# A graph attention kernel: reciprocals spread through DRAM, the gate's c product in three rounded passes, and another timetable

## What was changed

The reciprocals are no longer made wide before they are turned. TensorE turns a 128x16 tile in one transpose, ScalarE copies 16x128 to SBUF, one DMA writes it to DRAM, and another reads it back with each row repeated for 32 partitions. The last half of the last graph goes the old way. ScalarE rounds c to c_hi, and VectorE or GpSimd makes c_lo, both in the stage tile; the c half of the gate's product then has three rounded passes, and its weights are split as the others. y_out shares the memory of th. The heads 4 to 7 are packed in another order, head 7 and 6 earlier than before. VectorE takes 11 instead of 9 of the 32 copies of turned probabilities. The other ticks and the PSUM banks are set anew.

```diff
-AT_PACK = (-22, -16, -10, -4, 31, 38, 50, 44)
-AT_TURN_RECIP = (102, 155)
-AT_NORMALISE = (105, 174)
-AT_RECIP = (92, 140)
-AT_COPY_RECIP = (100, 153)
-AT_GATE_C = (188, 201, 211, 218)
-BY_VECTOR = (1, 2, 4, 6, 9, 16, 19, 20, 26)
...
+AT_PACK = (-20, -14, -8, -2, 33, 25, 4, 11)
+AT_TURN_RECIP = (77, 144)
+AT_GATE_C = (194, 204, 207, 212)
+AT_SEND_RECIP = (84, 150)
+AT_SPREAD_RECIP = (90, 160)
+AT_NORMALISE = (116, 176)
+AT_C_HI = (160, 181)
+AT_C_LO = (173, 192)
+AT_RECIP = (72, 136)
+AT_COPY_RECIP = (75, 140)
+BY_VECTOR = (0, 1, 5, 6, 7, 10, 15, 17, 19, 20, 22)
+C_LO_BY_POOL = (0,)
...
+        c_hi = stage[:, 0:2]
+        c_lo = stage[:, 2:4]
...
+        y_out = th[:].rearrange("p k (t i) -> p (k t) i", t=2)
         diff = sb("diff", [P, KT, N])
         summ = sb("summ", [P, KT, N])
-        y_out = sb("y_out", [P, NT, H])
-        w_hi = sb("w_hi", [P, 4, KT, H], F32R)
-        w_lo = sb("w_lo", [P, 4, KT, H], F32R)
-        w_gc = sb("w_gc", [P, KT, H])
+        w_hi = sb("w_hi", [P, 5, KT, H], F32R)
+        w_lo = sb("w_lo", [P, 5, KT, H], F32R)
...
+        rec_t = sb("rec_t", [HPH * NT, 2, P])
+        rec_d = nc.dram_tensor("rec_d", (2, HPH, NT, P), F32, kind="Internal").ap()
...
+            def send_recip(g, half):
+                sp.wait_ge(rec_copied, 2 * g + half + 1)
+                wait(sp, rec_in, 16 * (2 * g + half))
+                sp.dma_start(rec_d[half].rearrange("j t q -> (j t) q"), rec_t[:, half]).then_inc(rec_out, 16)
+
+            def spread_recip(g, half):
+                sp.wait_ge(rec_out, 16 * (2 * g + half + 1))
+                wait(sp, c_done, 2 * g + half)
+                sp.dma_start(recip_b[:], rec_d[half].rearrange("j t q -> j (t q)").unsqueeze(1)
+                             .to_broadcast([HPH, DK, N])).then_inc(rec_in, 16)
...
-            keep_going(5)
...
-                    keep_going(16)
+                    keep_going(17)
...
             def turn_recip(g, half):
-                pe.wait_ge(rec_wide, 2 * g + half + 1)
+                if (g, half) == (B - 1, 1):
+                    pe.wait_ge(rec_wide, 1)
+                else:
+                    pe.wait_ge(rec_done, 2 * g + half + 1)
                 if g == B - 1 and half == 1:
...
-                for qt in range(NT):
-                    last = turn(rows_bank(g, half)[:, qt * P:qt * P + P],
-                                s_wide[:, qt].rearrange("p j d -> p (j d)"), ident[:])
-                last.then_inc(rec_rows, 1)
+                if (g, half) == (B - 1, 1):
+                    for qt in range(NT):
+                        last = turn(rows_bank(g, half)[:, qt * P:qt * P + P],
+                                    s_wide[:, qt].rearrange("p j d -> p (j d)"), ident[:])
+                    last.then_inc(rec_rows, 1)
+                else:
+                    rec = s_rec[:, half * HPH:half * HPH + HPH].rearrange("p j t -> p (j t)")
+                    turn(misc[BANK_ROWS[half]][0:HPH * NT, 0:P], rec, ident[:]).then_inc(rec_rows, 1)
 
...
-                    keep_going(14)
+                    keep_going(23)
...
-                pe.wait_ge(c_done, 2 * g + kt + 1)
-                last = mm(gate_bank(g, oh)[:], w_gc[:, kt, oh * P:oh * P + P], c_t[:, kt],
-                          start=False, stop=(kt == KT - 1))
+                pe.wait_ge(c_lo_done[kt], g + 1)
+                if g == 0 and n == 0:
+                    pe.wait_ge(w_lo_done, 5)
+                cols = slice(oh * P, oh * P + P)
+                pairs = [(w[:, 4, kt, cols], a[:, kt]) for w, a in ((w_hi, c_hi), (w_lo, c_hi), (w_hi, c_lo))]
+                last = split_mm(gate_bank(g, oh)[:], pairs, start=False, stop=(kt == KT - 1))
...
+                if g == 0 and kt == 1:
+                    keep_going(5)
...
-                dve.wait_ge(rec_copied, 2 * g + half + 1)
+                if (g, half) == (B - 1, 1):
+                    dve.wait_ge(rec_copied, 2 * B)
+                else:
+                    dve.wait_ge(rec_in, 16 * (2 * g + half + 1))
...
+            def split_c_lo(g, half):
+                dve.wait_ge(c_hi_done, 2 * g + half + 1)
+                vec.tensor_tensor(c_lo[:, half], c_t[:, half], c_hi[:, half].bitcast(F32), ALU.subtract).then_inc(c_lo_done[half], 1)
...
+                wait(dve, rec_rows, 2 * (g - 1) + half + 1)
                 vec.reciprocal(s_rec[:, hs], s_val[:, hs]).then_inc(rec_done, 1)
-                dve.wait_ge(rec_done, 2 * g + half + 1)
-                wait(dve, rec_rows, 2 * g + half)
-                vec.tensor_copy(s_wide[:], s_rec[:, hs].rearrange("p j t -> p t j").unsqueeze(3)
-                                .to_broadcast([P, NT, HPH, DK])).then_inc(rec_wide, 1)
+                if (g, half) == (B - 1, 1):
+                    dve.wait_ge(rec_done, 2 * B)
+                    vec.tensor_copy(s_wide[:], s_rec[:, hs].rearrange("p j t -> p t j").unsqueeze(3)
+                                    .to_broadcast([P, NT, HPH, DK])).then_inc(rec_wide, 1)
...
             def copy_recip(g, half):
                 act.wait_ge(rec_rows, 2 * g + half + 1)
-                wait(act, c_done, 2 * g + half)
-                nc.scalar.copy(recip_b[:], rows_bank(g, half)[:]).then_inc(rec_copied, 1)
+                if (g, half) == (B - 1, 1):
+                    act.wait_ge(c_done, 2 * g + half)
+                    nc.scalar.copy(recip_b[:], rows_bank(g, half)[:]).then_inc(rec_copied, 1)
+                else:
+                    wait(act, rec_out, 16 * (2 * (g - 1) + half + 1))
+                    nc.scalar.copy(rec_t[:, half], misc[BANK_ROWS[half]][0:HPH * NT, 0:P]).then_inc(rec_copied, 1)
...
             def tanh(g, oh):
                 act.wait_ge(gate_mm, 2 * g + oh + 1)
-                wait(act, u_done, g)
+                wait(act, stored, 16 * g)
...
+            def split_c_hi(g, half):
+                act.wait_ge(c_done, 2 * g + half + 1)
+
+                act.wait_ge(s_mm, U * min(g + 1, B - 1) + Q - 1)
+                nc.scalar.copy(c_hi[:, half], c_t[:, half]).then_inc(c_hi_done, 1)
...
```

More of the change, by code:

```diff
@@ L30 @@
 AT_COPY = tuple(4 * u + 12 for u in range(32))
-AT_LOAD_X = (-324,)
-AT_LOAD_ADJ = (-221,)
-AT_PACK = (-22, -16, -10, -4, 31, 38, 50, 44)
-AT_STORE = (286,)
-AT_ATTEND_V = (54, 55, 55, 55, 104, 104, 104, 104, 125, 125, 127, 127, 140, 140, 140, 140)
-AT_TURN_F2 = (-172,)
-AT_TURN_RECIP = (102, 155)
[L38 to L41, removed]
-AT_GATE_C = (188, 201, 211, 218)
-AT_TURN_X1 = (-56, -48)
@@ L44 @@
-AT_PROJECT_QK = (-45, -35, -30, -29, -19, -14, -10, -6)
-AT_TURN_Y = (259, 261)
-AT_NORMALISE = (105, 174)
[L47 to L51, removed]
-AT_RECIP = (92, 140)
[L53 to L59, removed]
-AT_STATS_2 = (261, 261)
-AT_APPLY = (266, 275)
@@ L62 @@
-AT_COPY_RECIP = (100, 153)
[L63 to L77, removed]
-AT_X1_BACK = (-58,)
-AT_WEIGHTS = (-106, -105, -104, -103)
@@ L80 @@
-WEIGHTS_IN = -220
-FIRST, LAST = -324, 286
-BY_VECTOR = (1, 2, 4, 6, 9, 16, 19, 20, 26)
+AT_LOAD_X = (-318,)
+AT_LOAD_ADJ = (-188,)
+AT_PACK = (-20, -14, -8, -2, 33, 25, 4, 11)
+AT_STORE = (280,)
+AT_ATTEND_V = (57, 58, 59, 59, 105, 105, 106, 107, 124, 133, 133, 135, 140, 140, 140, 140)
+AT_TURN_F2 = (-170,)
+AT_TURN_RECIP = (77, 144)
+AT_PROJECT_V = (-3, 0, 16, 20)
+AT_TURN_Z = (-112, -105, -98, -89)
+AT_AGGREGATE = (-108, -102, -99, -96, -90, -85, -79, -77)
+AT_GATE_X = (171, 178, 190, 198)
+AT_GATE_C = (194, 204, 207, 212)
@@ new lines @@
+AT_TURN_X1 = (-54, -49)
+AT_PROJECT_QK = (-42, -39, -33, -29, -28, -18, -14, -9)
+AT_TURN_Y = (257, 260)
+AT_SEND_RECIP = (84, 150)
[3 more added lines that the diff above has]
+AT_C_LO = (173, 192)
+AT_MASK_Z = (-152, -147, -127, -126)
+AT_LEAKY = (-140, -111, -105, -104)
+AT_COPY_V = (12, 25)
+AT_GATED = (232,)
+AT_NODE = (-289, -238, -236, -227)
+AT_RECIP = (72, 136)
+AT_RESIDUAL = (-86, -70)
+AT_ELU = (-82, -69)
+AT_BIAS = (-119,)
+AT_Z_RECIP = (-94,)
+AT_STATS_1 = (-78, -68)
@@ new lines @@
+AT_SPLIT_X1 = (-50, -41)
+AT_STAGE_LO = (-31, -25, -16, -4)
+AT_STATS_2 = (261, 261)
+AT_APPLY = (267, 271)
+AT_COPY_RECIP = (75, 140)
+AT_COPY_Z = (-113, -105, -97, -90)
+AT_EXP_Z = (-120, -112, -101, -98)
+AT_SCALE_H = (-93, -93, -80, -78)
+AT_EXP_H = (-90, -78)
+AT_TANH = (207, 213)
+AT_COPY_X1 = (-57, -49)
+AT_STAGE_HI = (-37, -32, -18, -11)
+AT_NORM_2 = (269,)
+AT_GATE_SUM = (242,)
+AT_ADD_F1 = (-138, -136, -124, -122)
+AT_GATE_PARTS = (186,)
+AT_NORM_1 = (-62, -56)
+AT_MASK_FRONT = (-157,)
@@ L84 @@
+AT_MASK_BACK = (-130,)
+AT_X1_FRONT = (-60,)
+AT_X1_BACK = (-58,)
+AT_WEIGHTS = (-103, -102, -101, -100, -99)
+WEIGHTS_IN = -187
+FIRST, LAST = -318, 280
+BY_VECTOR = (0, 1, 5, 6, 7, 10, 15, 17, 19, 20, 22)
+C_LO_BY_POOL = (0,)
 BANK_F2 = 1
-BANK_Z = (0, 2, 1, 1)
-BANK_AGG = (0, 2)
+BANK_Z = (0, 0, 2, 0)
+BANK_AGG = (1, 2)
 BANK_V = (0, 2)
[L88 to L91, removed]
+BANK_ROWS = (1, 0)
+BANK_GATE = (0, 2)
+BANK_X1 = (1, 1)
+BANK_QK = (0, 2, 0, 2)
@@ L97 @@
 FIRST_BIAS = (-154,)
-FIRST_PROJECT_QK = (-45, -43, -44, -42, -19, -14, -10, -6)
```

(113 more changed lines are left out.)

## The program it belongs to

```python
# 16 graphs, 512 nodes, 256 features; layer 0 is attention by f1 + f2, then ELU
x = _layernorm(x + _L0_gnn_ref(x, adj, L0_gnn_W_fc, L0_gnn_W_attn), axis=-1)
# layer 1, NH = 8 heads, DK = 32
q = (x @ Wq.T).reshape(b, n, NH, DK)
k = (x @ Wk.T).reshape(b, n, NH, DK)
v = (x @ Wv.T).reshape(b, n, NH, DK)
scores = jnp.einsum('bqhd,bkhd->bhqk', q, k) / jnp.sqrt(jnp.float32(DK))
scores = jnp.where(mask, scores, -jnp.inf)
attn = jax.nn.softmax(scores, axis=-1)
c = jnp.einsum('bhqk,bkhd->bqhd', attn, v).reshape(b, n, h)
gate = jax.nn.sigmoid(jnp.concatenate([c, x], axis=2) @ Wg.T + bg)
x = _layernorm(x + (gate * x + (1.0 - gate) * c), axis=-1)
```

## Where the time went without the edit

| | |
|---|---|
| median of 3 runs | 973.91 us (973.62 to 974.55) |
| profiled execution | 973.1 us, span 971.3 us |
| granted TensorE clock, mean | 0.995 |
| TensorE busy | 938.6 us (97%) |
| VectorE busy | 865.9 us (89%) |
| ScalarE busy | 788.9 us (81%) |
| GpSimd busy | 282.5 us (29%) |
| window 520 to 580 us: TensorE, VectorE, ScalarE busy | 59.58, 55.93, 51.66 us |
| DMA issues of qk_pack (128 KB), x_in (512 KB), to landing | 2.8, 4.0 us |
| PE rounded passes from 39.18 to 42.17 us | starts 0.43 us apart |

### One profiled run, no edit

One profiled execution on the slowest core, in us unless ns is written; L12 is line 12 of the kernel. 1 busy time (PEld: TensorE's weight loads), 2 busy tenths in 40 slices (PEclk: granted clock), 3 DMA queues, 4 the chain that ended last, 5 costly groups with the idle time before them and its releaser, 6 DMA issues. The chain is left out here.

```text
span 971.3 us, 21582 instructions
## 1 busy us (share of the span) xinstructions
PE 938.6 (97%) x7002; PEld 725.8 (75%) x7002; DVE 865.9 (89%) x2371; ACT 788.9 (81%) x1905; POOL 282.5 (29%) x308
## 2 busy tenths in 40 slices
PE   6799999999999999999999999999999999999996
PEld 5586877778787787877778787777878778787664
DVE  6699899899999989999998999989999998988864
ACT  2288888978888798888879888897888879888783
POOL 2212042232313323241242315223231432322112
PEclk9899999999999999999999999999999999999999
DMA  5172603636244363524536252463624435341511
GB/s 188 45 195 72 168 23 89 174 88 153 61 110 113 88 174 87 133 60 108 137 89 173 64 126 74 99 164 88 157 65 112 103 89 152 88 109 39 127 32 44
DMA packets 64077, 103.48 MB, mean 107 GB/s; under 512 B 9280, under 2 KB 27104, under 8 KB 63968
## 3 DMA queue, kind: packets, MB, share of 16 engines
q1 hardware_dynamic: 63968, 102.11, 42.3%
HBM read 26.58 MB, written 8.39 MB: 36 GB/s over the span
## 5 line engine op out<-in xcount | busy, mean ns | idle before, releaser
L958 ACT ACTIVATE probs<-ps_s,s_min 128x512 f32<-128x512 f32 x512 | 360.7, 704 | 114.2 <-DVE s_min L715 103.4
L715 DVE CUSTOM_DVE_ANT_0 ps_s<-ps_s,mask_add 128x512 f32<-128x512 f32 x512 | 354.3, 695 | 62.0 <-PE ps_s L414 59.9
L425 PE MATMUL ps_t<-ident,probs 128*128 128x128 f32 x2048 | 309.8, 274 | 2.3 <-DVE probs_t L705 0.5
L425 PEld LDWEIGHTS ps_t<-ident,probs 128*128 128x128 f32 x2048 | 247.3, 140 | 84.0 <-issue 36.7
L414 PE MATMUL ps_s<-qk_pack 128*128 128x512 f32 x512 | 254.5, 497 | 4.3 <-ACT probs L958 2.3
L949 ACT COPY probs_t<-ps_t 128x512 f32<-128x512 f32 x368 | 220.1, 598 | 0.3 <-PE ps_t L425 0.3
L414 PEld LDWEIGHTS ps_s<-qk_pack 128*128 128x128 f32 x512 | 96.5, 189 | 50.0 <-ACT probs L958 23.5
L528 PE MATMUL misc<-x_in,z_t 128*128 128x256 f32 x512 | 127.2, 382 | 2.3 <-ACT z_t L978 2.2
L440 PE MATMUL ps_c<-probs_t,v 128*32 128x256 f32 x2048 | 124.2, 382 | 0.0
L1107 POOL TENSOR_TENSOR diff<-x_t,c_t 128x1024 f32<-128x1024 f32 x15 | 35.7, 2382 | 250.2 <-DVE c_t L723 250.2
L958 ACT ACTIVATION_READ_ACCUMULATOR probs<-ps_s,s_min 128x1 f32 x512 | 107.8, 210 | 0.0
(11 more groups left out here) (107 smaller groups left out, 1415.1 us busy)
## 6 DMA issues: line engine op xcount, KB each, us to landing
qk_pack<-stage SPq DMA_DIRECT2D x512, 128.0 KB, 2.8
adj_in<-adj SPq DMA_DIRECT2D x16, 1024.0 KB, 7.2
x_in<-x SPq DMA_DIRECT2D x16, 512.0 KB, 4.0
out<-y_out SPq DMA_DIRECT2D x15, 512.0 KB, 3.2
out<-y_out SPq DMA_DIRECT2D x2, 256.0 KB, 2.3
probs_t<-wq_t SPq DMA_DIRECT2D x1, 256.0 KB, 5.9
probs_t<-wk_t SPq DMA_DIRECT2D x1, 256.0 KB, 6.1
probs_t<-wv_t SPq DMA_DIRECT2D x1, 256.0 KB, 6.2
```

The lines of the kernel that those rows point to most:

```text
L425: last = turn(ps_t[u % 2][:, kt * P:kt * P + P], probs[:, u % 2, kt * P:kt * P + P], ident[:])
L715: vec.tensor_tensor_reduce(ps_s[u % 2][:], ps_s[u % 2][:], mask_add[:, g % 2, qt], -SCALE, BIG, ALU.add, ALU.min, s_min[:, u:u + 1]).then_ ...
L958: fun(probs[:, u % 2], ps_s[u % 2][:], ACT.Exp, bias=s_min[:, u:u + 1], scale=-1.0, accum_out=s_sum[:, h, qt:qt + 1]).then_inc(s_exp, 1)
```

## Expected

TensorE's stream was taken to set the pace; 10.2 us (c product) and 8.4 us (transposes) leave it, 2 us of waiting return: 973.9 - 18.6 + 2 = 957.3 us, predicted as 957, range 950 to 966.

## On the chip

The kernel now needs 1.5% less time.

The kernel after the change takes 958.27 us (median of 4 runs, 957.45 to 960.06) against 973.86 us (4 runs, 973.62 to 974.55): a ratio of 0.9847, 95% interval 0.9834 to 0.9859, or 15.6 us less. The profiled execution took 957.45 us with a span of 955.7 us; the granted TensorE clock was 0.994 in the mean.

A forecast was written before the change was run, and what follows sets the result against it.

The forecast's parts named there:

- What bounds the kernel: Whole kernel: TensorE sets the pace, busy 59.58 of 60 us from 520 to 580 us, unless VectorE, at 93%, becomes the limit.
- The transposes: Turns of the reciprocals: 31 of 32 keep one of four transposes, 31 x 3 x 0.09 = 8.4 us off TensorE's stream.
- The c product: Gate's c product: 64 float32 multiplications at 0.86 us become three rounded passes at 0.70 us, 10.2 us less.
- The 2 us of waiting over all graphs: Steady stretch: VectorE goes from 93% to about 96%, so TensorE waits a little more often, 2 us over all graphs.
- VectorE's fuller stream: VectorE, whole kernel: about 9 us more work in a span some 17 us shorter.
- The route through DRAM: Reciprocals, sent 26 to 32 ticks (about 0.44 us each) ahead of use; similar issues landed within 2.8 to 4.0 us: hidden.
- The way to a slower kernel: VectorE's fuller stream and late reciprocals cost TensorE over 0.7 us in each of 32 half graphs: about 978 us; slower 0.05.
- The start: Ahead of the first projections: more filler keeps TensorE busy, about 1 us back, which the fifth weight split may take away.

## Looking back

### Why the prediction was right in its sum, and where its terms missed

**What bounds the kernel: right, and this is the main cause.** The forecast was that TensorE's stream sets the pace and that what leaves it leaves the time. With the three dropped transposes put back at each of 31 turns, and nothing else, the kernel took 968.38 us instead of 958.27; with the float32 c product put back it took 966.08; with both 977.40, while the kernel before took 973.66. The shorter TensorE stream is worth 19.1 us, more than the whole gain of 15.6, and all else in the change costs 3.7 us net. In the profile of the kernel with both, some 1.7 us of these are a stretch at about half the TensorE clock (0.61 and 0.54 granted) in the last c product, which the kernels before and after don't have there. The middle of the kernel is free of this: a graph takes 57.56 us before and 56.25 after, and 57.40 with both put back.

**The transposes: a term too small.** They were put at 0.09 us each, 8.4 us, from four transposes followed at 0.36 us by a product's recorded start. That start is recorded 0.03 us after the fourth transpose's, while the transposes are 0.109 us apart, and putting 93 of them back cost 10.1 us.

**The c product: a term too large.** It was put at 64 x 0.16 = 10.2 us. Put back alone it cost 7.8 us, 0.49 us in each graph instead of 0.64. The length of the passes was right; a part of the saving only lengthened a wait of TensorE, the one ahead of the first transpose of hx, by 0.13 us in a graph. Both terms sum to 17.9 us against the 18.6 forecast.

**The 2 us of waiting over all graphs: near in size by luck, wrong in place.** VectorE's fuller stream was to cost a little in every graph. VectorE did get as full as forecast, 57.39 of 60 us busy in the window from 520 to 580 us (96%), against 55.93 before. But a graph in the middle went from 57.56 to 56.25 us, 1.31 us less, where the transposes put back cost 0.63 us of it and the float32 product 0.49; with both back it took 57.40 us, so the new order there even gives 0.16 us. The loss is in the last graph, 1.9 us, where there is no next graph to fill the gaps, and the forecast had no term for it:
- between the last c_t and the gate's product stand c_hi (0.63 us) and c_lo (1.21 us) with their handovers, 2.0 us instead of 0.06;
- tanh waits for the previous graph's store, as y_out and th share memory. With the float32 product in the last graph alone, the first of these was gone and tanh started at 944.38, 3.0 us after the issue of that store; the way from the last c_t to the end stayed at 15.2 us (15.3 after, 13.9 before). That both must go before the end gets shorter is argued from this; no kernel without both was run;
- one c_t waited 0.76 us for its reciprocals.

**The route through DRAM: hidden in the steady part, as forecast, but not at the end.** VectorE's waits between 100 and 860 us name no c_t. In the last graph this row of its timeline after the change shows 0.76 us, and the copy behind it made TensorE wait 0.68 us:

```profile
904.68 0.69 DVE L773 TENSOR_TENSOR c_t<-ps_c,recip_b 128x512 f32<-128x512 f32 x1 [0.76 <-issue]
```

The step that missed is the time that the route needs. It was taken from single issues that landed within 2.8 to 4.0 us. Here the read was issued at 898.25, 4.2 us after the write, as a store and four pieces of packing stand between them on the same queue, and c_t started 6.4 us later; in five kernels where this c_t waits, it starts 6.3 to 6.7 us after that issue. Its other input had been ready since about 892. In the middle the queue has the same order, but the ticks from the write to c_t last 14.9 us there (502.11 to 517.01) and 10.7 us in the last graph. With TensorE's passes back the same wait was 1.75 us.

**The way to a slower kernel: not met, and not ruled out.** It was to be a fuller VectorE and late reciprocals, with 978 us. In the kernel after the change neither shows in the middle. The kernel with the old way of the reciprocals at the new ticks took 983.65 us, and there TensorE does wait for VectorE at both turns of a graph, 0.45 us together, with VectorE less busy (56.78 of 60 us) than in the kernel after. So a result that VectorE makes a little late can hold TensorE while VectorE as a whole isn't full. ScalarE, which waits 0.71 us at one of the turns, has a part that isn't shown apart.

**The start: a step that failed, outside the sum.** More filler was to give about 1 us back, where rounded passes had their starts 0.43 us apart. They are 0.23 us apart there after the change. But the stretch at the lower clock only moved: the granted clock was 0.57 from 39 to 43 us before and 1.00 after, and from 50 to 55 us it was 1.00 before and 0.66 after, behind a stretch from 43 to 50 us in which TensorE was busy for 5.40 us. The first scores come 0.54 us earlier (48.43 against 48.97), those of the second graph 0.14 (99.79 against 99.93). The kernel with three more transposes, the same program up to there, has its first scores at 49.23, so 0.54 us isn't clear of the spread either.

### What to carry to other kernels

When one engine's stream is full, price a change by the distances between starts inside a run of equal instructions, and expect the full length back only where that engine never waits. Price the last pass of a pipeline by itself: what is hidden behind the next graph's work in the middle (rounding c, a trip through DRAM, memory shared by two tensors) stands on the chain there, and two such waits can end together, so that taking one away shows nothing. In engines with a fixed order, a timetable is made for the length of each chain; a kernel with a longer chain at the same ticks measures the ticks too. And look at the granted clock of a stretch before its length is put down to the change.

### What the runs showed of the hardware that was not expected

The same difference of two 128x512 tiles in SBUF, c_lo on VectorE, took 0.69 us in the median and 1.21 us in the last graph, where GpSimd's difference ran beside it from 941.12 for 1.26 us:

```profile
941.12 1.26 POOL L1175 TENSOR_TENSOR diff<-x_t,c_t 128x512 f32<-128x512 f32 x1 [4.37 <-DVE c_t L773]
...
941.72 1.21 DVE L811 TENSOR_TENSOR stage<-c_t,stage 128x512 fp32r<-128x512 f32 x1 [0.68 <-ACT stage L1094]
```

The Trainium skill, on the page "SBUF — State Buffer", section "SBUF: two separate sides", says that a VectorE operation with two inputs in SBUF and a GpSimd operation that reads SBUF exclude each other for a whole instruction. By that rule c_lo would run for its 0.69 us once GpSimd's difference has ended at 942.38; it ended at 942.93, 0.55 us later, so the trace agrees, to 0.14 us.

The wide copy of the reciprocals, 128x512 from 128x16, took 0.43 to 1.13 us in the kernel before, and 0.43 to 0.46 us in all 32 cases with the same code at other ticks. What ran beside it sorts the cases. In 14 graphs of the kernel before it ran beside GpSimd's making of the mask and took 1.12 to 1.13 us each time, and in 13 beside the last part of a 128x512 GpSimd operation on z and took 0.60 to 0.61 us; four of the other five took 0.43 us. One of the slow ones:

```profile
544.05 3.65 POOL L1092 TENSOR_SCALAR mask_add<-adj_in 128x1024 bf16<-128x1024 int32 x1 [10.46 <-issue]
544.25 1.12 DVE L795 COPY s_wide<-s_rec 128x512 f32<-128x512 f32 x1
```

Here the copy didn't wait for GpSimd's operation to end: it was over 2.3 us before it.
